# Small-head attention: the next key chunk is prepared among the steps of the current one, and biases move from the matmuls to the evictions

### What is the reference?

```python
def _L0_xattn_ref(query, key, value, key_padding_mask, Wq, bq, Wk, bk, Wv, bv, Wo, bo):
    H, NH, HD = 128, 16, 8
    q = (query @ Wq + bq).reshape(B, Sq, NH, HD).transpose(0, 2, 1, 3)
    k = (key @ Wk + bk).reshape(B, Sk, NH, HD).transpose(0, 2, 1, 3)
    v = (value @ Wv + bv).reshape(B, Sk, NH, HD).transpose(0, 2, 1, 3)
    scores = jnp.einsum('bhqd,bhkd->bhqk', q, k) * HD ** (-0.5)
    scores = jnp.where((key_padding_mask == 0)[:, None, None, :], -jnp.inf, scores)
    attn = jax.nn.softmax(scores, axis=-1)
    return jnp.einsum('bhqk,bhkd->bhqd', attn, v)...reshape(B, Sq, H) @ Wo + bo

def _L1_attn_ref(x, ...):    # the same attention without mask; q and k normalised first
    ...
    attn = jax.nn.softmax(jnp.einsum('bhnd,bhmd->bhnm', q * 8 ** -0.5, k), axis=-1)
    ...
```

### Which lines change?

The step list becomes periodic and is rotated by four steps: an opening and the first four steps stand ahead of the loop, and a turn of the loop holds steps 4 to 63 of chunk a and steps 0 to 3 of chunk a + 1. The units K, V, M and T of chunk a + 1 are spread over the steps of chunk a (K at steps 20, 36 and 52 and, for group 3, at step 4 of its own chunk; V at step 62 and at step 2), so group 3's steps carry the maxima of the next chunk's group 0. In the masked attention the number of chunks is known only at run time, so the last turn also prepares a chunk that is not used, with its first four steps. In odd steps the units stand ahead of the weighting matmuls. The bias matmuls of queries and keys go: ScalarE adds the bias as it writes the upper part, VectorE as it writes the rest. What remains for the keys, in the masked attention alone, is one single-row matmul in fp32r that adds the mask. The wait at the end of each chunk for GpSimd's sums moves behind the loop.

```diff
+    TAIL = 4
...
-    maxima = [[("M", n, t, r) for t in range(NTOK) for r in range(R)] for n in range(G)]
-    opening = [("K", 0), ("K", 1), ("V", 0), ("V", 1), ("K", 2), ("K", 3)] + maxima[0] + maxima[1][:3]
-    opening += [("T", 0, 0), ("T", 0, 1)]
-    steps = [[] for _ in range(NS)]
-    for n in range(G - 1):
-        rest = maxima[n + 1][3:]
-        for k, unit in enumerate(rest):
-            steps[16 * n + k * 14 // len(rest)].append(unit)
-        if n + 2 < G:
-            steps[16 * n + 14] += maxima[n + 2][:3]
-        steps[16 * n + 15] += [("T", n + 1, 0), ("T", n + 1, 1)]
-    closing = [("O", G - 1, 1)]
-    for n in range(G):
-        for h in range(2):
-            if (n, h) != (G - 1, 1):
-                steps[16 * n + 8 * h + 11].append(("O", n, h))
-    order = opening + [u for step in steps for u in step] + closing
+    def units_of(i):
+
+        out = []
+        n, k = divmod(i, 16)
+        group = lambda m: (m // G, m % G)
+        rest = MAXIMA[3:]
+        if k < 14:
+            out += [("M", *group(n + 1), t, r) for j, (t, r) in enumerate(rest) if j * 14 // len(rest) == k]
+        if k == 14:
+            out += [("M", *group(n + 2), t, r) for t, r in MAXIMA[:3]]
+        if k == 15:
+            out += [("T", *group(n + 1), h) for h in range(2)]
+        if k in (11, 3):
+            m, h = (n, 0) if k == 11 else (n - 1, 1)
+            out += [("O", *group(m), h)]
+        out += {4: [("K", 0, 3)], 20: [("K", 1, 0)], 36: [("K", 1, 1)], 52: [("K", 1, 2)], 62: [("V", 1, 0)],
+                2: [("V", 0, 1)]}.get(i, [])
+        return out
+
+    MAXIMA = [(t, r) for t in range(NTOK) for r in range(R)]
+    opening = [("K", 0, 0), ("K", 0, 1), ("V", 0, 0), ("K", 0, 2)] + [("M", 0, 0, t, r) for t, r in MAXIMA]
+    opening += [("M", 0, 1, t, r) for t, r in MAXIMA[:3]] + [("T", 0, 0, h) for h in range(2)]
+    first_steps = [(i, 0) for i in range(TAIL)]
+    turn_steps = [(i, 0) for i in range(TAIL, NS)] + [(i, 1) for i in range(TAIL)]
+    chunks = None if count else T // BANK
...
+    first_units = [in_use(0, placed(i, 0)) for i, _ in first_steps]
+    turn_units = [placed(i, off) for i, off in turn_steps]
...
+            body(Turn(0, opening=True), opening, first_steps, first_units)
             if count:
-                with eng.Fori(0, count(eng)) as a:
-                    body(lambda per, c: a * per + c, keys, keys)
-            else:
-                for k in range(T // BANK):
-                    body(lambda per, c: k * per + c, k_src[:, cols(k)], v_src[:, cols(k)])
-
-        N_LOADED = 16 * 8
+                total = count(eng)
+                with eng.Fori(0, total) as a:
+                    body(Turn(a), [], turn_steps, turn_units)
+                return total
+            for a in range(chunks):
+                body(Turn(a), [], turn_steps, [in_use(a, units) for units in turn_units])
+            return chunks
...
+                fetch(0)
                 with sp.Fori(0, count(sp)) as a:
-                    c, start = chunk(sp, a)
                     sp.wait_ge(S["keys_free"], a + 1)
-                    sp.dma_start(keys[:], A["ctxT"][:, bass.ds(start, BANK)]).then_inc(S["chunk_in"], 16)
-                    sp.dma_start(m_int[W:W + 1, :], A["mask_rows"][bass.ds(c, 1), :]).then_inc(S["chunk_in"], 16)
+                    fetch(a + 1)
...
-                    pe.matmul(ring[:, l % RING, :], w_q[:, n, :], q_src[:, cols(h)], start=True, stop=False)
-                    pe.matmul(ring[:, l % RING, :], w_rows[0:1, 0, n, :], extra[0:1, :], start=False, stop=True)\
+                    pe.matmul(ring[:, l % RING, :], w_q[:, n, :], q_src[:, cols(h)], start=True, stop=True)\
...
-                        pe.matmul(to, w_k[:, n, :], kT[:], start=True, stop=False)
-                        last = pe.matmul(to, w_rows[:, 1, n, :], extra[:], start=False, stop=True)
...
+                        last = pe.matmul(to, w_k[:, n, :], source(k_src, at_, later), start=True, stop=not count)
+                        if count:
+                            last = pe.matmul(to, w_mask[:], extra[:], start=False, stop=True)
...
-                    if i % 2 and i >= 3:
-                        weigh((i - 3) // 2)
-                    for u in step:
-                        unit(*u)
-                weigh(NX - 1)
-                for u in closing:
-                    unit(*u)
-
-            run(pe, body)
+
+                for u in ahead:
+                    unit(u)
+                for (i, off), here in zip(steps, units):
+                    if at_.has(off):
+                        scores(i, off)
+                    for u in here:
+                        unit(u)
+                    if i % 2 and i >= 3 and at_.has(off):
+                        weigh((i - 3) // 2, off)
+                    elif i == 1 and off:
+                        weigh(NX - 1, off - 1)
...
+            def upper(k, which, n, slot):
+
+                act.activation(hi[:, k % 2, :], ring[:, slot, :], ACT.Identity, bias=bias[:, which, 1, n:n + 1],
+                               scale=split[:, which:which + 1]).then_inc(S["hi_done"], 1)
...
+                    for u in here:
+                        if u[0] == "K":
+                            key(u)
...
+                        ins = dve.scalar_tensor_tensor(out=k_s[:, n, :], in0=got, scalar=bias[:, 1, 0, n:n + 1],
+                                                       in1=hi[:, n % 2, :], op0=ALU.add, op1=ALU.subtract)
...
-                dve.wait_ge(S["o_sum"], n_(4 * G, 4 * G))
...
+                    if count and i == 12:
+                        masked(at_.count(32, 64))
+                    for u in here:
+                        unit(u)
+
+            total = run(dve, body)
+            dve.wait_ge(S["o_sum"], total * (4 * G) + O_BASE)
```

More of the change, by code:

```diff
@@ new lines, in small_attention_stage, with in_use @@
+    MAXIMA = [(t, r) for t in range(NTOK) for r in range(R)]
[4 more added lines that the diff above has]
+    chunks = None if count else T // BANK
+    def in_use(a, units):
+        return [u for u in units if u[1] >= 0 and (chunks is None or a is None or a + u[1] < chunks)]
@@ L421, in small_attention_stage, with placed @@
+    def placed(i, off):
+        return [(kind, later + off, *arg) for kind, later, *arg in units_of(i)]
+    first_units = [in_use(0, placed(i, 0)) for i, _ in first_steps]
+    turn_units = [placed(i, off) for i, off in turn_steps]
+    N0 = 2 * G
+    start = [u for u in opening] + [u for units in first_units for u in units]
+    N1 = N0 + len(start)
+    place_first = {u: n for n, u in enumerate(start)}
+    order = [u for units in turn_units for u in units]
     place = {u: n for n, u in enumerate(order)}
-    NU, N0 = len(order), 2 * G
+    NU = len(order)
@@ L423, in small_attention_stage, with __init__, has, count @@
     assert NU % RING == 0
+    exact = {}
+    if chunks:
+        exact = {u: N0 + n for n, u in enumerate(start)}
+        for a in range(chunks):
+            for units in turn_units:
+                for kind, later, *arg in in_use(a, units):
+                    exact[(kind, a + later, *arg)] = len(exact) + N0
+    class Turn:
+        def __init__(self, a, opening=False):
+            self.a, self.opening = a, opening
+        def has(self, off):
+            return chunks is None or self.a + off < chunks
+        def count(self, per, c):
+            return self.a * per + c
+        def slot(self, u):
+            if self.opening:
+                return (N0 + place_first[u]) % RING
+            if chunks:
+                return exact[(u[0], self.a + u[1], *u[2:])] % RING
+            return (N1 + place[u]) % RING
+        def seen(self, u, before=0):
+            if self.opening:
+                return N0 + place_first[u] + 1 - before
+            if chunks:
+                return exact[(u[0], self.a + u[1], *u[2:])] + 1 - before
+            if u in place:
+                return self.count(NU, N1 + place[u] + 1 - before)
+            later = (u[0], u[1] + 1, *u[2:])
+            c = N1 - NU + place[later] + 1
+            return self.count(NU, max(c, N0 + place_first[u] + 1 if u in place_first else c) - before)
@@ L430, in small_attention_stage @@
         w_o = s.sb("w_o", [P, D])
-        w_rows = s.sb("w_rows", [GROUP, 2, G, P])
+        w_mask = s.sb("w_mask", [1, P], F32R) if count else None
+        mask_col = s.sb("mask_col", [1, P]) if count else None
         split = s.sb("split", [P, 2])
+        bias = s.sb("bias", [P, 2, 2, G])
         bias_v = s.sb("bias_v", [P, D])
@@ L468, in run, with source @@
         def run(eng, body):
+            body(Turn(0, opening=True), opening, first_steps, first_units)
             if count:
-                with eng.Fori(0, count(eng)) as a:
-                    body(lambda per, c: a * per + c, keys, keys)
-            else:
-                for k in range(T // BANK):
-                    body(lambda per, c: k * per + c, k_src[:, cols(k)], v_src[:, cols(k)])
```

(128 more changed lines are left out.)

99 lines of the change are left out of this document (45 added, 54 removed).

### Where does the old version spend its time?

The page is one execution under the profiler, slowest core; times in us unless marked ns, Lnnn a source line. Parts: engine busy times, 40 slices in busy tenths (PEclk is TensorE's granted clock), DMA queues, the critical chain, the costliest instruction groups (busy, mean ns, idle before and its releaser), DMA issues. The chain is left out here.

```text
span 4782.5 us, 68907 instructions
## 1 busy us (share of the span) xinstructions
PE 4329.2 (91%) x21823; PEld 2153.7 (45%) x21823; DVE 2806.1 (59%) x3447; ACT 2436.3 (51%) x4388; POOL 2820.9 (59%) x1598
## 2 busy tenths in 40 slices
PE   6988879989898998799699999999999999999973
PEld 2333345545454555233445445454444545445431
DVE  3656576868686685556655555555555555555405
ACT  1344555657565564155355555555555555555530
POOL 0000075758576573000198888888888897888880
PEclk8678889999999999588799999999999999999985
DMA  0000000000000000000100000000000000000000
GB/s 19 3 3 0 0 37 23 3 25 12 14 15 12 19 6 4 9 1 1 33 2 2 3 3 1 4 1 3 3 3 2 1 4 2 3 3 1 1 0 10
DMA packets 17985, 34.62 MB, mean 7 GB/s; under 512 B 3418, under 2 KB 12250, under 8 KB 16746
## 3 DMA queue, kind: packets, MB, share of 16 engines
q1 hardware_dynamic: 17642, 30.22, 2.0%
HBM read 29.69 MB, written 0.52 MB: 6 GB/s over the span
## 5 line engine op out<-in xcount | busy, mean ns | idle before, releaser
L1190 POOL TENSOR_TENSOR xat_p_sum<-xat_p_sum,xat_p_full 128x1024 f32<-128x1024 f32 x768 | 1833.6, 2387 | 230.4 <-ACT xat_p_full L1140 194.4
L1231 DVE TENSOR_REDUCE xat_part<-xat_ring 128x2 f32<-128x1024 f32 (+1 forms) x815 | 934.0, 1182 | 549.9 <-PE xat_ring L1009 547.1
L1140 ACT ACTIVATE xat_p_full<-xat_sc 128x512 f32<-128x512 f32 (+1 forms) x1632 | 870.1, 593 | 727.4 <-PE xat_sc L1049 691.4
L1035 PE MATMUL xat_acc<-xat_p_full,xat_v 128*64 128x512 f32 (+1 forms) x3264 | 792.0, 605 | 0.0
L1048 PE MATMUL xat_sc<-xat_q_hh,xat_k_hl 128*128 128x512 f32 (+1 forms) x1632 | 777.3, 476 | 15.1 <-ACT xat_p_full L1140 13.7
L1049 PE MATMUL xat_sc<-xat_q_lm,xat_k_h 128*128 128x512 f32 (+1 forms) x1632 | 645.7, 396 | 0.0
L1048 PEld LDWEIGHTS xat_sc<-xat_q_hh,xat_k_hl 128*128 128x128 f32 (+1 forms) x1632 | 303.5, 186 | 302.1 <-issue 155.6
L1882 POOL TENSOR_TENSOR loc_weights_n<-loc_probs,loc_rinv 128x512 f32<-128x512 f32 (+1 forms) x384 | 326.1, 870 | 169.4 <-DVE loc_rinv L2012 169.3
L1866 POOL TENSOR_TENSOR loc_sind<-loc_qk,loc_tab 128x512 f32<-128x512 f32 x192 | 239.8, 1272 | 229.9 <-DVE loc_squares L1935 168.6
L1035 PEld LDWEIGHTS xat_acc<-xat_p_full,xat_v 128*64 128x64 f32 (+1 forms) x3264 | 197.0, 136 | 368.7 <-issue 290.0
L1532 PE MATMUL loc_pr<-loc_w_qkv,loc_xs 128*128 128x512 f32 x576 | 296.8, 640 | 55.9 <-DVE loc_cosd L1929 42.9
(11 more groups left out here) (418 smaller groups left out, 6851.4 us busy)
## 6 DMA issues: line engine op xcount, KB each, us to landing
loc_w_qkv<-in_L_ffn_w SPq DMA_DIRECT2D x6, 1536.0 KB, 7.4
loc_w_o<-in_L_ffn_wo SPq DMA_DIRECT2D x6, 512.0 KB, 3.5
xat_ctxT<-in_ctxT SPq DMA_DIRECT2D x12, 256.0 KB, 2.7
xat_w_qk<-in_L_xattn_wqk SPq DMA_DIRECT2D x16, 128.0 KB, 2.0
loc_w<-in_L_ffn_w SPq DMA_DIRECT2D x6, 341.0 KB, 3.0
loc_w<-in_L_ffn_w SPq DMA_DIRECT2D x6, 192.0 KB, 2.3
loc_rope<-in_rope SPq DMA_DIRECT2D x1, 1024.0 KB
xat_w_o<-in_L_xattn_wo SPq DMA_DIRECT2D x16, 64.0 KB, 1.8
```

The costliest lines, as they stand in the source:

```text
L1035: last = pe.matmul(acc[h * GROUP:(h + 1) * GROUP, :], v[0:size, t, e * GROUP:(e + 1) * GROUP], p_full[0:size, (e * NT + t) % RING, cols(h) ...
L1140: act.activation(p_full[0:size, at_.buffer(t), cols(h)], sc[0:size, n % 3, :], ACT.Exp, scale=GROUP ** -0.5).then_inc(S["exp_done"], 1)
L1190: pool.tensor_tensor(p_sum[:, e, :], first_in, p_full[:, at_.buffer(t), :], ALU.add)\
L1231: ins = dve.tensor_reduce(part[:, 2 * t:2 * t + 2, c], slot[:, :, 0:chunks[c][1]], AX.X, ALU.max)
```

### What were the times without the change?

| | |
|---|---|
| median of 3 runs | 4798.25 us (4797.1 to 4805.53) |
| span of the profiled execution | 4782.5 us |
| TensorE matmuls busy | 4329.2 us (91%) |
| VectorE busy | 2806.1 us (59%) |
| ScalarE busy | 2436.3 us (51%) |
| masked attention, from its first query matmul to its last O | 88.9 to about 573 us |
| self-attention of 8-wide heads, likewise | 1945.9 to about 2273 us |

### Faster or slower?

Faster: a run takes 1.3% less time than it did.

| | before | after |
|---|---|---|
| median | 4797.68 us (4 runs, 4781.96 to 4805.53) | 4729.6 us (4 runs, 4719.88 to 4753.03) |
| ratio | | 0.9872, 95% interval 0.9837 to 0.9907 |
| span of the profiled execution | 4782.5 us | 4718.0 us |
| masked attention: first query matmul to first exponential | 78.6 us | 42.8 us |
| masked attention: first exponential to end of last O | 404.6 us | 420.3 us |

The change is faster, by some 1.3%, or about 61 us by the ratio: less than half of the 140 forecast. The profiled execution of the changed kernel is the fastest of its four, with a mean granted clock of 0.935 over the whole kernel; the slowest, 4753.03 us, had 0.922. The two lead-ins gave 70 us. The self-attention's loop gave 19. The masked attention's loop, where the two inner openings had been taken out, became 16 us longer.

A forecast was written before the change was run, and what follows sets the result against it. Limits alternate: ring work with ScalarE nearly idle between chunks, TensorE inside steps. Terms 146 + 15 + 50 - 78 = 133 us, rounded up to 140, gave 4658 us, 8 times in 10 between 4605 and 4725.

The forecast's parts named there:

- the 140 forecast: Whole kernel: the change was to save 133 us by the summed terms, rounded up to 140.
- 94 for the two inner openings: Masked loop: boundary stretches of 53 and 41 us between chunks vanish, part of 146 us for all three.
- the gain it saw in the clock behind openings: Behind all three removed boundaries: the clock no longer stays at 0.50, so the steps there gain together 15 us.
- the work put back: Work of the removed stretches returns among the steps: 78 us given back in all, 18 a chunk plus 6.
- without the pause some 13 steps a boundary gain 0.36 us, together 15: Behind each boundary, steps at clock 0.50 and 1.9 us each were to speed up to 1.54 us.
- its rival: Keys prepared among steps stall all engines, clock stays half at 1.9 us a step: about 4835 us; slower given 0.04.
- the 18 us that the forecast added: Per chunk: group 3's 16 steps slow to 1.54 us, 8 us; keys and values stall perhaps 10 us.
- 50 us forecast: First openings of both attention stages: bias matmuls, some key work, a key and a value leave; about 25 us each.
- The removal of the bias matmuls: Lead-ins: 16 of 1.14 us in masked queries, as many in the other stage, some 6 us of keys each.
- The forecast gave it 24 us: Masked loop's chunk nobody uses: pays the 18 us of put-back work once more, plus 6 for four extra steps.
- forecast to fall by 39 us: Self-attention loop: its 52 us boundary stretch goes, 18 us of work returns, and steps behind it gain clock.

### Why the forecast of a faster kernel was right and its size wrong

**The main cause of the measured outcome.** The masked loop, from its first exponential to the end of its last O, did not get shorter, 420 us for 405, since TensorE's clock fell to its lower level (1.2 GHz) in the middle of its chunks. A chunk has four groups of 16 steps, and each group prepares one key. Six of the twelve groups lost the clock 5.5 to 6.5 us after the start of that key unit and took 212 us together, where three with the same units kept full speed and took 28.5 each: 41 us lost. (The twelfth, the loop's first, came to half clock as it had before: 37.9 us, for 35.4.) Two more, behind the turns of the loop, took 77.8 instead of 57: 21 us. These 62 us are about the whole difference between the 361 us that the forecast's terms give for this stretch (405 before; less 94 for the two inner openings; less 10, two thirds of the gain it saw in the clock behind openings; plus 60 for the work put back) and the 420 measured. The trace shows the falls directly, and taking away either of two things brought about 30 of the 62 us back: with the weighting ahead of the maxima again, the loop took 390 us; without the 0.49 us mask matmul in the key units, 390; with both, 377. So the falls in the middle of a chunk come with the order and the key units together, and not with the hardware loop: unrolled for its three chunks, the first two took as long as before (274 us for 271). These stretches are from one profiled execution each; the mean granted clock over the whole kernel agrees in all four timed executions, 0.922 to 0.935 with the change and 0.935 to 0.940 with either of the two undone.

**The step that failed: "without the pause some 13 steps a boundary gain 0.36 us, together 15".** Behind each of three removed openings, some 13 steps that had run at half clock were to run at full clock. The forecast took the pause of the openings as the only thing that slows the clock, and so counted every step after it at full speed. It gave the low clock a sentence as the way to end slower, for the whole of the loop, but no price in the sum. Nothing of the 15 us came: the three groups behind a chunk's end took 32.9, 29.8 and 35.0 us before and 36.9, 40.9 and 38.2 after, 18 us more, a part of it for the keys that they now prepare, and again with 17 to 27 us at half clock each. And in the middle of the masked chunks, where the clock had held at 1.00, it now fell. The kernel lay between the forecast and its rival: half clock for 174 of 420 us, against 137 of 405 before. A group at full clock, in which TensorE had been busy for 23.7 of 26.5 us, had become one with 24.0 of 28.6; its gaps of 0.3 us or more went from four, of at most 0.55 us, to six, of at most 0.77.

The Trainium skill, in "TensorE: Matmul & The Clock Gate", section "A second HAM failure mode: psum-queue depth-cycling", describes a kernel whose short idle times between groups of matmuls let the clock go back and forth between its two levels. This trace agrees in what is seen: 0.50 and 1.00 in turn, with no gap on TensorE in the masked loop longer than the 1.75 and 1.91 us at its turns, and most of 0.5 to 0.8. It does not show that the gaps are the cause: up to the fall, a group that lost the clock has the same two gaps (0.73 and 0.65 us) as one that kept it (0.74 and 0.64).

**The pace at full clock was right.** Before, the second to fourth groups of a chunk took 26.5, 25.0 and 17.2 us at full clock (the last 16.1 for fifteen of its steps); with a first one at the pace of the second that is 95 us, and with the 18 us that the forecast added for the maxima in the fourth group and for keys and values, 113. Measured: 4 x 28.5 = 114. Part of it is the order in odd steps, which the forecast gave no price: alone, in the kernel before, it made it 0.6% slower (interval 0.44 to 0.82%), 0.8 to 1.4 us a group at full clock. With the maxima of an odd step right behind its scores, VectorE has both pairs of maxima in a row and then nothing during the weighting: its idle time ahead of the maxima went from 2.5 to 3.8 us a group at full clock, and to 2.2 with the order undone. Over the whole masked stage it went from 40.6 to 99.1 us and back to 57.4, but most of that is the low clock: a group that lost the clock early has 10.6.

**The lead-ins were sized too low: 50 us forecast, 70 measured.** The removal of the bias matmuls was priced at half clock with the rest left as it was. But the queries' matmuls then ran mostly at full clock, and the granted clock stayed at 1.00 until 110 us. In the masked stage the queries' part went from 32.1 to 9.9 us, 22 where 18 had been counted, and the keys, values and maxima behind it from 46.5 to 32.9, 14 where about 7 had been. The ring's tile after (minimum, median and maximum ns, first and last start):

```profile
L585 PE MATMUL L_xattn_ring<-all_xT,L_xattn_w_q x16: 592/593/1222, 88.2 to 97.3; 128*128 128x512 f32 x16
```

Before, the median was 1142 ns, and they took from 88.9 to 117.9 us. Here the clock helped, which the forecast had not counted either: the lead-in's mean was 0.71, for 0.50.

**The unused chunk probably cost more than was said.** The forecast gave it 24 us: 18 for its keys, values and maxima, 6 for its four steps. With the loop unrolled for three chunks and the fourth left out, the last chunk took 102 us for 149. Of these 47 us, 12 lie in its first group, which holds no work of the unused chunk; the other 35 lie where that work had stood. There the clock had been at half for 41 us, and without a next chunk to prepare it stayed at 1.00. So this term, too, seems mis-sized by the clock; since the turns of the loop went with the same edit, it isn't shown apart from them.

**The self-attention came nearer.** Its loop, which has no mask matmul and no hardware loop, was forecast to fall by 39 us and fell by 19. Its middle groups kept 1.00, at 27.8 us with a key, and the group behind the end of the first chunk took 38.2 at 0.64, for 35.0 at 0.60 before: the clock that the forecast had hoped to keep over the boundary was lost there too, with no turn of a hardware loop.

**The rival, a slower kernel with keys that stall all engines and half clock throughout, was right on the clock and wrong on its extent.** A group that lost the clock early took 37 us, 1.3 times as long as at full clock, but half clock held for 41% of the masked stretch (174 of 420 us) and, in the self-attention, for 55 of 233 us.

Open: what about the key unit tips the clock, and why three groups with the same units kept it. That the mask matmul matters is shown (31 us for 6 us of work); whether by its time, by its single row of weights, or by the place it shifts others to, was not tried, and without it two groups that had kept the clock lost it for 7 us each. Nor is it settled what lowers the clock around the end of each chunk. VectorE's gap at the turn of the loop is not needed for it: unrolled, the gap was gone and the group behind the chunk's end kept the clock, but the group ahead of it was at half for 24 us in place of 7; and with both reliefs it was still at half for some 14 us around each of the two turns.

### What carries over to other kernels?

When work is moved out of a pause into a loop, check not only that each engine has the time for it, but what it does to TensorE's clock: price each moved piece at both levels, and look in the trace for the gaps that it opens on TensorE. Where one engine feeds two others, as TensorE feeds ScalarE and VectorE here, try the long run of work that the second does not need (the weighting) between the pieces for it and not behind them: here that gave 36 us. A term of clock belongs in the sum, with its sign open, even where the pause that cost it is removed.

### What did the runs show of the hardware that was not expected?

- The clock can fall without any long pause: a group took 37.5 us with half clock for 24 of them and no gap on TensorE above 0.85 us, where one with the same work kept the clock and took 28.6. Taking 12 matmuls of 0.49 us out of the stretch gave 31 us.
- Half clock did not cost half of its time here: a group at half clock for 24 us took 37.5 us, 9 more than at 1.00. VectorE's 23.2 us of work and ScalarE's 17.5 are the same in both.
- At a turn of the hardware loop VectorE stood for 3.36 us between two instructions, for 2.5 of them with its input ready, and TensorE, behind the full ring of three buffers, for 1.75 us. With the loop unrolled VectorE stood for 1.08 us at the same place, and TensorE not at all.
